# One more semaphore wait ahead of one row gather in four, in the edge loop of a graph network layer

**Profile.** One profiled execution on the slowest core, in us unless ns is written; L12 is line 12 of the kernel. 1 busy time (PEld: TensorE's weight loads), 2 busy tenths in 40 slices (PEclk: granted clock), 3 DMA queues, 4 the chain that ended last, 5 costly groups with the idle time before them and its releaser, 6 DMA issues. The chain is left out here.

```text
span 1405.4 us, 26920 instructions
## 1 busy us (share of the span) xinstructions
PE 1326.3 (94%) x7213; PEld 794.4 (57%) x7213; DVE 1028.0 (73%) x2395; ACT 819.6 (58%) x2054; POOL 851.8 (61%) x923
## 2 busy tenths in 40 slices
PE   6876899999999999999999999999987899999996
PEld 2553456565565555555555555555584555555553
DVE  8999489999999899998999999999866322222100
ACT  7589567777777777776777777777653111111111
POOL 3568577777777777777777777777410344444411
PEclk9899799999999999999999999999999899999998
DMA  8333133444443444444433333333534255555521
GB/s 253 155 115 106 52 112 116 122 126 126 126 127 113 127 127 128 127 126 142 126 111 111 111 111 111 111 112 112 100 108 159 60 168 168 164 162 161 163 38 18
DMA packets 66656, 172.59 MB, mean 123 GB/s; under 512 B 15016, under 2 KB 23576, under 8 KB 65975
## 3 DMA queue, kind: packets, MB, share of 16 engines
q0 software_dynamic: 44208, 105.65, 27.1%
q1 hardware_dynamic: 22398, 66.38, 14.2%
HBM read 148.64 MB, written 18.08 MB: 119 GB/s over the span
## 5 line engine op out<-in xcount | busy, mean ns | idle before, releaser
L1176 PE MATMUL PS<-prod,oneh 128*64 128x256 f32 x2052 | 468.1, 382 | 4.3 <-DVE region_s L978 2.2
L585 POOL DMA_INDIRECT recs<-rec_d,inv_i x342 | 323.0, 945 | 111.8 <-issue 71.0
L596 POOL DMA_INDIRECT gath<-table_d,recs x342 | 323.5, 946 | 106.8 <-issue 77.6
L1176 PEld LDWEIGHTS PS<-prod,oneh 128*64 128x64 f32 x2052 | 269.8, 137 | 196.5 <-issue 76.5
L743 ACT ACTIVATE oneh<-oneh,recs 128x64 f32<-128x64 f32 x1026 | 282.1, 338 | 137.6 <-DVE oneh L955 135.1
L1169 PE MATMUL PS<-prod,oneh 128*64 128x256 f32 x1368 | 355.9, 392 | 0.0
L1157 PE MATMUL PS<-wf_sb,h_t 128*128 128x512 f32 x684 | 333.0, 609 | 3.2 <-DVE h_t L941 3.2
L966 DVE TENSOR_TENSOR prod<-PS,gath 128x768 f32<-128x768 f32 x342 | 323.8, 947 | 0.0
L978 DVE TENSOR_TENSOR region_s<-region_s,PS 128x512 f32 x342 | 231.0, 676 | 12.9 <-issue 9.9
L750 ACT COPY PS<-c_rep 128x512 f32<-128x512 f32 x338 | 190.0, 583 | 86.5 <-DVE prod L966 85.5
L964 DVE TENSOR_TENSOR prod<-PS,gath 128x256 f32<-128x256 f32 x342 | 143.0, 418 | 59.7 <-DMA gath<-table_d,recs 38.0
(11 more groups left out here) (261 smaller groups left out, 1495.9 us busy)
## 6 DMA issues: line engine op xcount, KB each, us to landing
region_r<-wu SPq DMA_DIRECT2D x16, 512.0 KB, 4.4
region_r<-wd SPq DMA_DIRECT2D x16, 512.0 KB, 4.6
region_u<-wu SPq DMA_DIRECT2D x16, 512.0 KB, 4.2
region_u<-wd SPq DMA_DIRECT2D x16, 512.0 KB, 4.7
recs<-rec_d,inv_i POOLq DMA_INDIRECT x342, 2.5
gath<-table_d,recs POOLq DMA_INDIRECT x342
region_u<-rec_in SPq DMA_DIRECT2D x1, 5168.0 KB, 21.7
rec_d<-region_u SPq DMA_DIRECT2D x1, 5168.0 KB
```

Source lines behind the costliest of these rows:

```text
L585: nc.gpsimd.indirect_dma_start(out=recs[:, q % RING, k, :], out_offset=None, in_=rec_d, in_offset=bass.IndirectOffsetOnAxis(ap=inv_i[:, t: ...
L596: nc.gpsimd.indirect_dma_start(out=gath[:, t % GRING, :], out_offset=None, in_=table_d, in_offset=bass.IndirectOffsetOnAxis(ap=recs[:, q % ...
L1176: return nc.tensor.matmul(to, oneh[:, slot, 1 + i, :], prod[:, slot, P_Q:P_B + i + 1:1 + i, :], start=i == 0, stop=i == 2, skip_group_chec ...
```

**Timings so far.**

| | before |
|---|---|
| time, median of 3 runs | 1410.33 us (1408.08 to 1410.83) |
| profiled execution, its own time | 1407.6 us |
| its span | 1405.4 us |
| granted TensorE clock, mean | 0.978 |
| PE busy | 1326.3 us (94%) |
| DVE busy | 1028.0 us (73%) |
| POOL busy | 851.8 us (61%) |
| ACT busy | 819.6 us (58%) |

**Reference program.**

```python
x = x + gnn(layernorm(x), src, dst, edge_attr_20, edge_weight, edge_attr_3, ...)
x = x + ffn(layernorm(x)[None], Wg, W1, b1, W2, b2)[0]      # experts choose their rows
# gnn, for 1250 nodes of 512 numbers and 41250 edges (idx_i = src, idx_j = dst):
xs, xv = node features times W_in2f_s, W_in2f_v             # the table, 1250 x 512
h = softplus(f_ij @ Wf1 + bf1) - log(2)                     # first layer, per edge
W = (h @ Wf2 + bf2) * rcut_ij[:, None]                      # second layer, per edge
x_ij = products of W with xs[idx_j], xv[idx_j] and the edge's direction
agg = segment_sum(x_ij, idx_i, num_segments=n)
...
```

**Patch.** In a round's second tile (k = 1), from round 2 on, GpSimd holds the row gather until `w_ready` has counted `QUAD * q`, which is the last second layer of the round ahead (round q-1). The value is reached after the sums of round q-2 and before those of round q-1. Nothing else differs.

```diff
--- before.py
+++ after.py
@@ -593,6 +593,8 @@
                         hold(pool, recs_in[q % RING], 16 * QUAD * (q // RING) + 16 * tiles_of(QUADS - 1 - q), pool_passed)
                     if t >= GRING:
                         hold(pool, s_done, 2 * (t - GRING + 1), pool_passed)
+                    if k == 1 and q >= 2:
+                        hold(pool, w_ready, QUAD * q, pool_passed)
                     nc.gpsimd.indirect_dma_start(
                         out=gath[:, t % GRING, :], out_offset=None, in_=table_d,
                         in_offset=bass.IndirectOffsetOnAxis(
```

**Forecast.** The prediction took GpSimd's issues to bound the edge loop. It added 0.3 us for an early wait and at most 0.8 us for 84 holds, forecasting 1410.9 us, between 1407.0 and 1414.0.

**Outcome.** The edit hardly moved the run time (+0.13%).

| | before | after |
|---|---|---|
| median of 30 runs each | 1409.67 us (1407.54 to 1412.26) | 1411.59 us (1407.69 to 1414.78) |
| ratio after / before | | 1.0013, 95% interval 1.0007 to 1.0020 |
| profiled execution, its own time | 1407.6 us | 1413.7 us |
| its span | 1405.4 us | 1412.0 us |
| GpSimd's first record gather of the loop | 150.05 us | 153.21 us |

In this series the changed kernel was slower by 0.13%, 1.9 us (1.0 to 2.8). The forecast of 1410.9 us and "within 0.2%" holds. The two profiled executions differ by more than the medians do: 3.2 us of it had arisen before the loop began.

What follows compares the result with a forecast made beforehand.

Steps and rivals of the forecast that it cites:

- within 0.2%: Whole kernel: the changed time stays within 0.2% of the time before, chance 0.71.
- In the edge loop GpSimd itself sets the pace: Edge loop: GpSimd's 684 indirect DMAs take 10.0 us per round of eight; TensorE, at 9.85 us undisturbed, follows.
- Mid-loop the value is reached 3.1 us before the gather, and the wait finds it there: Tile 221, round 55: count reached at 708.84 us, gather at 711.98, so the wait costs only its instructions.
- A hold's instructions are hidden: All 84 holds: instructions seem hidden behind GpSimd's 1.25 us issues, at no more than 0.01 us each, 0.8 us.
- The rival on record: Hold instructions not hidden in GpSimd's pace: 0.06 us each, 10 us, 1420 us; slower by over 0.2% had chance 0.18.
- The early wait: Tile 9, first with the hold: gather at 182.38 us, second layer done at 182.52, start perhaps 0.3 us late.
- the sum: Whole change: 0.3 us early wait plus 0.8 us for 84 holds, under 0.1%.
- later rounds slack: Edge loop after tile 9: GpSimd loses 0.15 us a round on TensorE, so later rounds have slack.
- At the loop's end it is held for some us, free: Loop's end, after record gathers stop: GpSimd catches up, is held some us, but those rows are multiplied well after landing.

**Why the prediction was right, and where its terms were off.**

- **The main cause.** The change is worth next to nothing because GpSimd, whose issues set the pace of the edge loop at one per 1.25 us, has issues queued ahead while its instruction stream waits at the new hold. The stream waited at all 84 new holds, until 0.04 us after the count was complete (at tile 221 from 710.32 to 714.48 us), and yet 81 of the 84 gathers came no later. Two came late while it mattered: by 0.91 and 0.48 us at tiles 9 and 53, near 186 and 297 us, and by 0.92 and 0.65 in a second trace of the changed kernel. Nothing gives such a delay back: with the first hold alone, made one second layer later, GpSimd's issues stopped for 4.70 us near 184 us, and from the first record gather to TensorE's last second layer, at 1023 us, it took 4.8 us more than in a kernel whose holds find their count. That early delays pass to the end in full is shown. That the measured 1.9 us (1.0 to 2.8) are these delays is not: they sum to 1.4 and 1.6 us in the two traces, but a second series of 12 runs measured a ratio of 0.9999 (0.9987 to 1.0010) for the same kernel, and with the 84 holds on a count a round older, which delay nothing in their trace, it was 1.0012 (1.0001 to 1.0023). The times alone do not tell the kernels apart.
- **"In the edge loop GpSimd itself sets the pace": right.** TensorE free-runs at 9.85 us a round only until its slack is used up. TensorE's rounds in the timeline of the changed kernel, as their first matmuls start:

```profile
299.27 2.84 PE L1159 MATMUL PS<-wf_sb,h_t 128*128 128x512 f32 x6
309.12 2.84 PE L1159 MATMUL PS<-wf_sb,h_t 128*128 128x512 f32 x6
319.22 2.84 PE L1159 MATMUL PS<-wf_sb,h_t 128*128 128x512 f32 x6
```

  9.85 us, then 10.10, and from there a mean of 10.0. Before the change the first round that was clearly longer began at 424 us, and at 353 us in a second trace, so the early delays had eaten slack; the end followed GpSimd's last issues by the same 20.9 us in both.
- **"Mid-loop the value is reached 3.1 us before the gather, and the wait finds it there": the number was right, the reading was not.** It was 3.4 us in the changed kernel. But the wait came earlier than the gather: the stream got past the hold before it 2 to 4.5 us ahead of the count, then stood. It cost nothing because the issues ahead ran on. The forecast measured the slack of the issue and took it for that of the hold; that no delay came of it mid-loop is what it had right.
- **"A hold's instructions are hidden": right.** The forecast left up to 0.8 us for them. With four reached holds ahead of every row gather, 1336 in all, the pitch was 1.2497 us against 1.2498: nothing. A reached hold took 0.10 us of the instruction stream, which had the time. The rival on record, 0.06 us an instruction or 10 us in all, did not appear.
- **The early wait was mis-sized: 0.3 us was forecast, 0.91 measured.** Before the change the count for tile 9 was complete 0.14 us after its gather had started, and the forecast added 0.2 us or so for the signal's way. It takes 0.79 us from the matmul's modelled end to the gather's start (184.66 + 1.02 = 185.68 to 186.47), of which 0.04 go to the hold and 0.75 from the hold to the start of the issue behind it. That number gives 182.52 + 0.79 - 182.38 = 0.93 us from the trace of before.
- **It is not there in every execution, which the forecast missed.** With TensorE's first second layer 15.7 to 15.9 us after the first record gather, tile 9's gather was late in both traces of the changed kernel; with 13.7 us, in the kernel with the first hold alone, it was not, by a margin of 0.2 us.
- **The delay at tile 53 was missing from the sum.** The forecast gave later rounds slack, and they have it: from the hold to its gather it is 0.75 us at tile 9, 2.49 at tile 49 and about 3.5 from tile 65 on, mostly. But at tile 53 the stream pauses for 2.38 us in all eight traces, the kernel before included, and the slack was 0.5 to 0.7 us too small for it.
- **"At the loop's end it is held for some us, free": right.** 6.0 us at the last gather, and VectorE's last product still came 1.6 us after the start of TensorE's last second layer, as before.
- **What stays open.** Why the stream pauses at tile 53. And GpSimd's first record gather, some 30 us before the first new delay, came at 150.05 and 149.68 us in the kernel before but at 152.1 to 154.7 us in all six traces with another GpSimd program. The difference arises well before the loop: the first of GpSimd's 61 instructions of line 571 began at 58.0 to 58.9 us in all eight traces, the last at 141.1 and 140.8 us in the kernel before and at 143.5 to 145.8 us in the six. The timed runs of the experiments do not move by 2 to 5 us (1408.65 to 1410.07 us against 1408.81 to 1408.98, the deliberately delayed kernel aside), so most of it belongs to the executions that were profiled, but a part of about a microsecond may be real.

**What to carry to other kernels.**

Ask of a new wait two things: when the gather behind it is due against when its count is complete plus the way from there (0.79 us here), at the start, in the middle and at the end of the loop; and whether that engine's issues set the pace. A wait may hold up an engine's instruction stream in every round and cost nothing, as long as the issues queued ahead last longer. Here they did behind 81 of 84 holds. A delay that does reach the issues is paid in full when these have no idle time to give it back. So look at the stream's own records (POOLq) and not only at the gaps between issues: the gaps hide how close a wait is to costing something. Where a change is worth 0.1%, sum the waits in the trace against a second trace of the unchanged kernel, because two executions differ by more than the change.

**What the runs showed of the hardware.**

- 1336 pairs of a reached wait and a semaphore increment, four ahead of each row gather, left GpSimd's pitch at 1.25 us for an indirect DMA of 128 rows: 0.945 us of issue and 0.30 us of gap.
- GpSimd's instruction stream runs ahead of its indirect DMAs: at tile 221 six issues, 7.5 us, lay between the last hold that it passed (710.32 us) and the gather that it stood before (717.89 us).
- From the modelled end of a matmul to the start of a GpSimd gather that waits for it and has no issue ahead of it: 0.79 us, three times out of three, 0.04 of it to the hold. In the stream a reached hold takes 0.10 us, and a step over one indirect DMA to the next hold 0.55 us.
- That an issue's row ends before its data has moved: a gather took 0.95 us on GpSimd's row, and before the change the one that began at 706.98 us was used at 710.17, 3.2 us later, with VectorE waiting for it. The Trainium skill (Perfetto Trace Analysis, DMA Instruction — SWDGE (GPSIMD)) says that the profile's end of such an instruction comes when the last descriptor is written and not when the data has moved. This case's trace agrees: 0.95 us on the row, 3.2 us to the use.
- The phase between TensorE and GpSimd differs from execution to execution before TensorE's first second layer. Granted clock from 150 to 175 us, just ahead of tile 9, in the changed kernel and, below it, in the kernel with the first hold alone (the stretch; each engine's busy time and count; then the clock, the DMA share and GB/s):

```profile
150.00:175.00 25.00, 20.50 (x59) 11.87 (x57) 9.71 (x27) 8.14 (x24) 16.61 (x18) 0.59 0.22 60
```

```profile
150.00:175.00 25.00, 20.51 (x70) 12.26 (x70) 11.57 (x29) 9.99 (x27) 17.16 (x18) 0.66 0.23 61
```

  A mean of 0.59 against 0.66 is more time at the lower of TensorE's two levels, 1.2 instead of 2.4 GHz; in the kernel with the holds on an older count it was 0.73. The lower level also came earlier: from 153 to 155 us the clock was 0.50 in the changed kernel, 0.90 and 1.00 in the two others. ScalarE began its first softplus of the loop 5.31 us after the first record gather in the changed kernel and 3.16 us with the first hold alone, and TensorE's first second layer, for which it stood idle 3.2 us in both, carries the same 2.15 us on. That a late phase and an early fall of the clock go together is what the traces show; that the one makes the other was not tried.
- The time of an execution exceeded its span by 2.2 us in the kernel before and by 1.7 to 1.9 us in every kernel with another GpSimd program, so by spans the differences are 0.4 us larger than by times.
